# Where the value sum of a segmented softmax is computed: ahead of the running-maximum scans into a transposed SBUF tile, or behind them in place in PSUM

### What is the reference?

```python
h = node_h @ W_fc.T
eh = edge_h @ W_fcr.T                      # the logits, 64 features per edge
m = jax.ops.segment_max(eh, dst, num_segments=N)
ex = jnp.exp(eh - m[dst])
alpha = ex / jax.ops.segment_sum(ex, dst, num_segments=N)[dst]
agg = jax.ops.segment_sum(alpha * (h[src] + eh), dst, num_segments=N)
```

### Which lines change?

The values are no longer written to the tile `VB`, feature by feature, ahead of the 64 maximum scans. They are computed behind the running maximum, in place over the logits in PSUM (`l`), edge by edge, and the weighing reads them from PSUM through a view with the axes swapped and writes `VB`. The semaphore `valued`, which frees the gather buffer, is thus raised behind the maximum. In L1, TensorE waits before it overwrites the logits of the step before for the second weighing (`ml2`) where it waited for the maximum (`maxed`), and VectorE waits for the gathered rows only behind the maximum.

```diff
@@ TensorE, step
                         if g == 0 and not start:
-                            pe.wait_ge(maxed, ch)
+                            pe.wait_ge(ml2, ch * 2)
@@ VectorE, step
-                    l, v = lg_p[:, :, :], val_of(b)
+                    l, v, by_feature = lg_p[:, :, :], val_of(b), lg_p[:, :, :].rearrange("p t f -> p f t")
...
-                    dve.wait_ge(rows_in[b], (i + 1) * 16 * TS)
                     if one:
                         dve.wait_ge(lg, (ch + 1) * NGR)
                     else:
                         dve.wait_ge(side_in, ch * 16 + 16)
+                        dve.wait_ge(rows_in[b], (i + 1) * 16 * TS)
...
-                    dve.tensor_tensor(by_edge(VB[:, :, :]), v, l, ALU.add).then_inc(valued, 1)
...
                     dve.tensor_tensor(Hh[:, 0:TS, :], Hh[:, 0:TS, :], l, ALU.max).then_inc(maxed, 1)
+                    if not first:
+                        dve.wait_ge(summed, ch * 2 * F)
+                    if one:
+                        dve.wait_ge(rows_in[b], (i + 1) * 16 * TS)
                     dve.wait_ge(maxed, ch + 1)
+                    dve.tensor_tensor(l, v, l, ALU.add).then_inc(valued, 1)
                     dve.wait_ge(valued, ch + 1)
                     dve.tensor_copy(lastmax[:, :], Hh[:, TS - 1, :]).then_inc(cp, 1)
                     def weigh(h):
                         dve.wait_ge(expd, ch * 2 + 1 + h)
                         e = slice(h * HF, (h + 1) * HF)
-                        dve.tensor_tensor(VB[:, e, :], VB[:, e, :], PB[:, e, :], ALU.mult).then_inc(ml2, 1)
+                        dve.tensor_tensor(VB[:, e, :], by_feature[:, e, :], PB[:, e, :], ALU.mult).then_inc(ml2, 1)
```

### Where does the old version spend its time?

The page is one execution under the profiler, slowest core; times in us unless marked ns, Lnnn a source line. Parts: engine busy times, 40 slices in busy tenths (PEclk is TensorE's granted clock), DMA queues, the critical chain, the costliest instruction groups (busy, mean ns, idle before and its releaser), DMA issues. The chain is left out here.

```text
span 24216.7 us, 113497 instructions
## 1 busy us (share of the span) xinstructions
PE 4210.8 (17%) x22758; PEld 3202.0 (13%) x22758; DVE 11770.1 (49%) x32045; ACT 3105.3 (13%) x3839; POOL 11836.6 (49%) x12292
## 2 busy tenths in 40 slices
PE   1222224444440111112222211111100000000000
PEld 1111123333330100001111111111100000000000
DVE  4544554444446233333333346666644454566666
ACT  0101111111110111112222211111100000111111
POOL 5444434333332666654444455555465555545444
PEclk7555557666665555555555555555555555555555
DMA  2111111111114111111111122222222221222222
GB/s 60 38 34 39 38 49 44 44 44 44 44 40 204 41 52 49 52 45 43 43 44 40 44 69 83 84 83 85 76 59 55 63 62 54 89 96 98 99 97 83
DMA packets 546330, 1518.63 MB, mean 63 GB/s; under 512 B 263864, under 2 KB 264397, under 8 KB 494082
## 3 DMA queue, kind: packets, MB, share of 16 engines
q1 hardware_dynamic: 151550, 1028.87, 11.1%
q0 software_dynamic: 392160, 467.91, 9.5%
q10 hardware_dynamic: 2068, 16.12, 0.2%
HBM read 714.46 MB, written 803.57 MB: 63 GB/s over the span
## 5 line engine op out<-in xcount | busy, mean ns | idle before, releaser
L923 POOL DMA_INDIRECT rows<-tab,idx x6656 | 6420.4, 965 | 5273.0 <-issue 2073.0
L571 POOL DMA_INDIRECT moved_rows<-recs,sidx x1664 | 1623.4, 976 | 2362.4 <-DVE sidx L685 1863.6
L1226 DVE TENSOR_TENSOR_SCAN rows<-held,last,rows 128x64 f32<-128x64 f32 (+1 forms) x4992 | 1421.4, 337 | 2055.6 <-issue 1902.7
L923 POOL DMA_INDIRECT rows<-in_x,idx x1664 | 1591.8, 957 | 1691.0 <-DMA idx<-src_d 1191.2
L923 POOL DMA_INDIRECT rows<-sums,idx x1664 | 1573.8, 946 | 1580.1 <-DMA idx<-sedge 1080.3
L1609 DVE TENSOR_TENSOR_SCAN DN<-XB,last,VB 128x52 f32<-128x52 f32 x4096 | 1062.1, 313 | 1261.8 <-issue 1261.4
L1609 DVE TENSOR_TENSOR_SCAN DN<-XB,last,PB 128x52 f32<-128x52 f32 x4096 | 957.4, 307 | 555.4 <-issue 432.7
L2029 DVE TENSOR_TENSOR_SCAN own<-keep_p,lastu,own 128x64 f32<-128x64 f32 x1690 | 543.9, 345 | 1198.7 <-issue 1188.3
L654 DVE CUSTOM_DVE_ANT_0 junk<-pV,ohh 128x98 f32<-128x98 f32 x1664 | 425.5, 256 | 1377.2 <-remote 1137.5
L321 DVE TENSOR_TENSOR oh_dl<-dig_dl,held 128x2048 bf16<-128x2048 uint16 (+1 forms) x104 | 237.7, 2286 | 1485.5 <-remote 1143.0
L986 PE MATMUL dist_ps<-dist_w,a3T 65*128 65x512 f32 x416 | 392.8, 1100 | 3259.8 <-ACT a3T L1010 2347.3
(11 more groups left out here) (416 smaller groups left out, 16622.0 us busy)
## 6 DMA issues: line engine op xcount, KB each, us to landing
sums<-DN SPq DMA_DIRECT2D x64, 3328.0 KB
sums<-rows SPq DMA_DIRECT2D x52, 2048.0 KB
rows<-tab,idx POOLq DMA_INDIRECT x6656
maxes<-H SPq DMA_DIRECT2D x64, 1664.0 KB
spread<-zeros SPq DMA_DIRECT2D x52, 1040.0 KB
own<-spread SPq DMA_DIRECT2D x26, 2080.0 KB
dists<-Y SPq DMA_DIRECT2D x104, 512.0 KB
recs<-sums SPq DMA_DIRECT2D x26, 2048.0 KB, 16.2
```

The lines of the kernel that those rows point to most:

```text
L571: pool.indirect_dma_start(moved_rows if fill else rec, bass.IndirectOffsetOnAxis(ap=idx[b][:, j:j + 1], axis=0), recs[b][:, j, :], None).t ...
L923: pool.indirect_dma_start(rows[b][:, j, :], None, table, bass.IndirectOffsetOnAxis(ap=idx[b][:, j:j + 1], axis=0)).then_inc(rows_in[b], 16)
L1226: dve.tensor_tensor_scan(rows[b][:, :, f], k, rows[b][:, :, f], last[:, f:f + 1], ALU.mult, ALU.add).then_inc(scanned, 1)
```

### How fast was the old version?

| | |
|---|---|
| time, median of 3 runs | 24218.6 us (24210.73 to 24219.56) |
| the profiled execution: its own time, and its span | 24218.6 us, 24216.7 us |
| VectorE (DVE) busy | 11770.1 us, 49% |
| GpSimd (POOL) busy | 11836.6 us, 49% |
| TensorE (PE) busy, ScalarE (ACT) busy | 4210.8 us, 3105.3 us |
| scans for the running maximum, 4096 | 901.5 us, 304 ns each |
| scans for the sums, 2 x 4096 | 957.4 us and 1062.1 us, 307 and 313 ns each |
| idle time of DVE just before the sum scans | 555.4 us and 1261.8 us, nearly all "issue" |

### What happened to the run time?

The kernel now needs 1.3% more time.

After the change the kernel takes 24523.3 us (median of 4 runs, 24517.4 to 24562.2) against 24219.1 us before: a ratio of 1.0128, 95% interval 1.0113 to 1.0142. It is 304 us slower.

A forecast was written before the change was run, and what follows sets the result against it. VectorE sets both softmax passes' pace, its issue limited during gathers. Up to 7 us a step saved against 7 to 11 us of scans pushed later; step ends about 3 us later, 64 x 2.5 = 160 us slower: 24380 us, between 23780 and 24640.

The forecast's parts named there:

- taken alone the cheap addition saves up to 7 us a step, 450 us: Both softmax passes: cheaper addition, placed where VectorE waits for exponents, saves up to 7 us in each of 64 steps.
- it writes transposed, so it is dear; in place it costs what the maximum costs: Addition at the step's head: 7.05 us because it writes transposed; in place 3.62 us, like the maximum.
- the gather starts 10 to 14 us later, and the step ends later for it: Buffer freed only behind the addition, 25 us (L1) or 29 us (L3); gather starts later, step ends about 3 us later.
- The small extra that was feared from TensorE's logits in L1: TensorE's logits, held up by the same gather, may add a little time in L1; no size given.
- a gather leaves VectorE about 105 instructions, 60 from a buffer: During a gather of roughly 68 us VectorE gets through about 105 of a step's 200 instructions, some 60 buffered.
- The count of 105: VectorE instructions that get through during one gather, of a step's 200, whatever their length; the rest run outside it.
- refills slowly: VectorE's supposed buffer of some 60 instructions refills slowly during a gather, about 4 instructions issued in 6 us.
- the buffer covers the sum scans: Rival: sum scans at the gather's start run from the buffer, 7 us a step kept, 23770 us; faster by over 0.2%: 0.31.

### Why was the prediction right, and where it was too small?

**The main cause.** The change frees the gather's buffer behind the maximum instead of at the head of the step. The 52 indirect DMAs of GpSimd, which take some 65 us, therefore start 26 us into a step of L1 instead of 14 to 15 us, and 30 to 37 us into a step of L3 instead of 16 us (L1 and L3 are the two softmax passes, of 32 steps each), just ahead of the 128 sum scans of VectorE. During a gather VectorE's pace falls from one scan in 0.22 us to one in about 1.24 us and stays there until 5 to 8 us after its end (the slow stretch); before the change it fell 31 to 36 us into the gather, after it 14 to 17 us in L1 and 21 to 23 us in L3. The idle time before the sum scans grew from 30.2 to 44.2 us a step in L1 and from 29.9 to 38.8 us in L3, against 7 us a step saved. With 8 of the 52 indirect DMAs left, the idle time before the sum scans that nothing explained was gone, and the change made the kernel 403 us faster, in both passes: they lose only where the gather runs. That it is the later release was shown by itself for L1, 243 us of the loss: moving only the release, with the old arithmetic kept, made L1 308 us longer. In L3, which lost 100 us, the release moved alone made the pass 94 us shorter; there the loss comes only with the new arithmetic added, and why is open.

**The step "taken alone the cheap addition saves up to 7 us a step, 450 us".** Right. Without the gather the change saved 403 us. In the full kernel the addition took 3.63 us instead of 7.05 us, and the wait for exponents in L1 fell from 4.3 us to 0.8 us a step. An addition in the cheap layout with the release left early made L1 82 us shorter, though the weighing cost 2.3 us a step more there.

**The step "it writes transposed, so it is dear; in place it costs what the maximum costs".** Right: 3.63 us against 3.62 us for the maximum. The Trainium skill, page "SBUF — State Buffer", section "Door 1: The DMA port swizzle", says that SBUF serves 16-byte lines and that an access which goes on to a new line each time pays for it; the write with a stride of 208 bytes, 7.05 us, agrees.

**The step "the gather starts 10 to 14 us later, and the step ends later for it".** Right in direction, and for L1 in size: the start moved by 11 to 13 us there. In L3 it moved by 14 to 20 us. The small extra that was feared from TensorE's logits in L1 was next to nothing: 0.3 us a step of idle time before the scans that read them.

**The step "a gather leaves VectorE about 105 instructions, 60 from a buffer"**, which gave 3 us a step and 160 us in all. Here the size was off. Measured: 304 us, 4.8 us a step, 7.6 us in L1 and 3.1 us in L3. L3 came out as forecast, L1 lost more than twice as much. The count of 105 is what failed, as a constant. VectorE started 102 instructions during a gather of L1 before, on average, but 82 after; in L3 it was 116 and 115. The 20 that a gather of L1 no longer lets through must run outside it, which at 0.22 us each is an estimate of 4.4 us a step, about what L1 lost beyond the forecast of 3 us. The part ahead of the slow stretch shrank with it: in L1 from 66 to 85 instructions in 31 to 36 us to 38 to 49 in 14 to 17 us. With the late release alone a gather of L1 let 96 through and one of L3 133. In L1 TensorE and ScalarE have their burst of transposes in the same stretch, and their exchange stalls too (one wait of 31 us between two copies of ScalarE in a single step). That all engines share what runs out would explain why L1 loses more than L3; it is an inference, and no run isolated it. The buffer of instructions that "refills slowly" is also in doubt as a picture: with the late release alone, VectorE's sequencer was past all scans of a step of L3 while four or five of them had yet to start, the last 5 to 6 us later, with the engine idle in between. The 24523 us lay inside the range of 23780 to 24640 us; the loss of 160 us that was forecast was about half of the 304 us measured.

**The strongest way to the other side, "the buffer covers the sum scans".** It did not happen in the changed kernel, where the pace fell at scan 37 to 48 in L1 and 74 to 84 in L3. In L3 with the late release alone the pace fell only at scan 97 to 110 of 128, and L3 became 94 us shorter than before. But the slow stretch did not lose its hold even there: of the 14 us a step that were gone before the scans, 9.2 us came back between the last scan and the copy behind it and 3.3 us at the head of the next step. So a later gather isn't bad in itself; it depends on how much VectorE gets through while it runs. (The 23770 us given for this rival lie just below the range, so the range left it out.)

**What stays open.** What exactly the gather takes from VectorE. It is not the semaphore update of each scan: 4 instead of 128 updates a step moved the time by under 50 us. In L3, 194 us between the late release alone (3201 us) and the whole change (3395 us) are explained only in part: a useless operation of 3.6 us behind the gather's start pushed the slow stretch back by some 14 scans and took 8.5 us a step from the idle time before the scans, where some 19 had been expected, but put 5.0 us behind them; an operation of 7 us at the head of the step pushed it back by next to nothing. The scans themselves are not what gets slow: one that starts alone in the slow stretch takes 0.33 us, and the mean of all is 0.31 us; and ScalarE, too, started its copies late. So a clash of the scans' own reads and writes with those of the gather does not explain it. The Trainium skill, page "Runtime: NRT & Kernel Launch", section "Instruction fetch mechanics", says that an engine's instructions are streamed in blocks of 256 by a DMA queue of its own and that the cost is mostly hidden. In the slow stretch of 58 us of the step looked at, the profile shows one packet of 8 KB on the instruction queue, at 15060.9 us, and the pace stayed at one scan in 1.24 us behind it. Together with the scans that the sequencer had already passed, this speaks against a late supply of instructions; no run settles it.

### What carries over to other kernels?

Ask of a moved operation not only what it costs but which semaphore it raises, and what that starts: here a cheaper addition freed a DMA buffer 11 to 20 us later and lost more than it saved. Where an engine runs many short instructions, look at the windows for a stretch in which "issue" is all that holds it, find what else runs in exactly that stretch, and thin that out in a run: with 8 of 52 indirect DMAs the idle time was gone. When idle time before a group of instructions falls, look whether it has moved behind them: of 14 us a step, 12.5 us had. Keep an early release apart from the arithmetic that needs the data, if a tile for it can be had.

### What did the runs show of the hardware that was not expected?

- During 52 back-to-back indirect DMAs of GpSimd, VectorE's scans start at full pace for 14 to 36 us and then at one in about 1.24 us, and this lasts 5 to 8 us beyond the last indirect DMA.
- In that slow stretch VectorE's sequencer is ahead of the engine: in each step of L3 with the late release alone it was past all 128 scans while four or five had yet to start, the last of them 5 to 6 us later. And the copy that waits for the scans alone came 9 us after the last of them.
- A transposed view of PSUM cost VectorE nothing here: the weighing of 1664 elements took 1.88 us out of PSUM with a stride of 256 bytes and 1.89 us out of a contiguous SBUF tile, but 3.04 us out of SBUF with the same stride.
- Removing 124 of 128 semaphore updates from a row of scans of 0.22 us each changes their time by less than 1 us a step.
